# Filling the Q and K strips from on-chip memory instead of from copies in device memory

## The edit

The two copies in device memory are gone. Each strip is filled by three transfers straight out of `q_hl` or `k_hl` (8 partitions of the strip from 32 partitions of the source, 64 KB each), so twelve transfers for Q and twelve for K of each block. ScalarE issues those of Q, SyncE those of K. Both do it in steps 1 to 4 of the max half, three transfers a step. The splits of the next block wait until the transfers out of `q_hl` and `k_hl` have ended.

```diff
-            def store_hl(strips, t, src, stored):
-                for c in range(3):
-                    sp.dma_start(strips[:, 8 * c:8 * c + 8, :, :].rearrange("j r g n -> (r g) j n"),
-                                 t[:, src[c], :].bitcast(F32)).then_inc(stored, 16)
-
-            def store_q(b):
-                sp.wait_ge(q_split, 2 * b + 2)
-                if b > 0:
-                    sp.wait_ge(qk_loaded, STRIPS * b)
-                store_hl(q_dram, q_hl, (0, 0, 1), q_stored)
-
-            def store_k(b):
+            def load_k(b, j):
                 sp.wait_ge(k_split, 2 * b + 2)
-                store_hl(k_dram, k_hl, (0, 1, 0), k_stored)
...
+                if b >= 2:
+                    sp.wait_ge(soft_scored, UNITS * (b - 1))
+                for c, src in enumerate((0, 1, 0)):
+                    sp.dma_start(Ks[32 * j + 8 * c:32 * j + 8 * c + 8, b % 2, :, :].bitcast(F32),
+                                 k_hl[j:P:4, src, :].bitcast(F32)).then_inc(k_in[b % 2], 16)
...
                     if i == 1:
                         load_num(b - 1)
+                    if STRIPS_AT <= i < STRIPS_AT + 4:
+                        load_k(b + 1, i - STRIPS_AT)
                     if i == MT_STEPS[0] + 1:
                         load_m(b, 0)
...
-                if b + 2 < NB:
-                    store_q(b + 2)
-                    store_k(b + 2)
...
-            def load_qk(b, j):
-                if j == 0:
-                    act.wait_ge(q_stored, 48 * b + 48)
-                    act.wait_ge(k_stored, 48 * b + 48)
-                    if b >= 2:
-                        act.wait_ge(soft_scored, UNITS * (b - 1))
-                for strips, src in ((Qs, q_dram), (Ks, k_dram)):
-                    act.dma_start(strips[32 * j:32 * j + 24, b % 2, :, :].bitcast(F32), src[j]).then_inc(qk_loaded, 16)
...
+            def load_q(b, j):
+                act.wait_ge(q_split, 2 * b + 2)
+                if b >= 2:
+                    act.wait_ge(soft_scored, UNITS * (b - 1))
+                for c, src in enumerate((0, 0, 1)):
+                    act.dma_start(Qs[32 * j + 8 * c:32 * j + 8 * c + 8, b % 2, :, :].bitcast(F32),
+                                  q_hl[j:P:4, src, :].bitcast(F32)).then_inc(q_in[b % 2], 16)
...
             def split_k(b):
                 dve.wait_ge(k_ps_ready, b + 1)
                 if b > 0:
-                    dve.wait_ge(k_stored, 48 * b)
+                    dve.wait_ge(k_in[(b - 1) % 2], STRIPS * ((b - 1) // 2 + 1))
...
                 if n == max_order(b)[0]:
-                    pe.wait_ge(qk_loaded, STRIPS * (b + 1))
+                    pe.wait_ge(q_in[b % 2], STRIPS * (b // 2 + 1))
+                    pe.wait_ge(k_in[b % 2], STRIPS * (b // 2 + 1))
```

More of the change, by code:

```diff
@@ L162, in dram @@
             return nc.dram_tensor(name, shape, F32).ap()
-        q_dram = dram("q_dram", [4, 24, PL, BLK + 16])[:, :, :, 0:BLK]
-        k_dram = dram("k_dram", [4, 24, PL, BLK + 16])[:, :, :, 0:BLK]
         m_dram = dram("m_dram", [2, H // 2, BLK])
@@ L280, in build @@
         strips_set, ones_stored = sem("strips_set"), sem("ones_stored")
-        q_stored, k_stored, qk_loaded = sem("q_stored"), sem("k_stored"), sem("qk_loaded")
+        q_in, k_in = ([sem(f"{t}_in{i}") for i in range(2)] for t in "qk")
         max_scored, soft_scored, max_done = sem("max_scored"), sem("soft_scored"), sem("max_done")
@@ L305, in build @@
         WREC_DMAS = 16 * 3
-        STRIPS = 16 * 8
+        STRIPS = 16 * 12
         LN1, MIX = 3, 5
@@ L350, in after_tile @@
                     load_w(q + WB)
-            def store_hl(strips, t, src, stored):
-                for c in range(3):
-                    sp.dma_start(strips[:, 8 * c:8 * c + 8, :, :].rearrange("j r g n -> (r g) j n"),
-                                 t[:, src[c], :].bitcast(F32)).then_inc(stored, 16)
-            def store_q(b):
-                sp.wait_ge(q_split, 2 * b + 2)
-                if b > 0:
-                    sp.wait_ge(qk_loaded, STRIPS * b)
-                store_hl(q_dram, q_hl, (0, 0, 1), q_stored)
-            def store_k(b):
-                sp.wait_ge(k_split, 2 * b + 2)
-                store_hl(k_dram, k_hl, (0, 1, 0), k_stored)
[L367 to L370, removed]
+            def load_k(b, j):
+                sp.wait_ge(k_split, 2 * b + 2)
+                if b >= 2:
[3 more added lines that the diff above has]
+                                 k_hl[j:P:4, src, :].bitcast(F32)).then_inc(k_in[b % 2], 16)
             def store_m(b, side):
@@ L471, in _ @@
             load_x(1)
-            store_q(0)
-            store_k(0)
-            load_first_q()
+            for j in range(4):
+                load_k(0, j)
             sp.wait_ge(strips_set, 1)
@@ L478, in _ @@
             sp.dma_start(wrec[:, :, B2:REC], b2_rows[:, :].unsqueeze(1).broadcast_to((E, P, D))).then_inc(wrec_stored, 16)
-            store_q(1)
-            store_k(1)
+            for j in range(4):
+                load_k(1, j)
             sp.dma_start(wo_sb[:, :], wo).then_inc(wo_in, 16)
@@ L747, in max_half @@
                     for j in range(4):
-                        load_qk(1, j)
+                        load_q(1, j)
                     act.dma_start(wrec[:, :, 0:B1], w1).then_inc(wrec_stored, 16)
@@ L763, in max_half @@
                     if 0 < b < LAST and STRIPS_AT <= i < STRIPS_AT + 4:
-                        load_qk(b + 1, i - STRIPS_AT)
+                        load_q(b + 1, i - STRIPS_AT)
             def soft_half(b):
@@ L791, in _ @@
             take_xTf(3)
-            load_first_k()
+            for j in range(4):
+                load_q(0, j)
             clear_first()
@@ L989, in split_q @@
                 if b > 0:
-                    dve.wait_ge(q_stored, 48 * b)
+                    dve.wait_ge(q_in[(b - 1) % 2], STRIPS * ((b - 1) // 2 + 1))
                 nc.vector.tensor_scalar(q_hl[:, 0, :], b_ps, cols[:, 0:1], None, ALU.add).then_inc(q_split, 1)
@@ L1053, in norm_o @@
                 if g == 0:
-                    dve.wait_ge(q_stored, 48 * NB)
+                    dve.wait_ge(q_in[1], STRIPS * NB // 2)
                 nc.vector.reciprocal(rec_t[:, g, :, :], ps[:, :, :, HD]).then_inc(o_step, 1)
```

## The computation

```python
xn = layernorm(x)
q = (xn @ Wq + bq)                      # per head: 8 channels
k = ((xn @ Wk + bk) @ Wl + bl)
v = ((xn @ Wv + bv) @ Wl + bl)
attn = softmax(q @ k.T / sqrt(8))       # per sequence and head
a = (attn @ v) @ Wo + bo
logits = (xn @ gate_w + gate_b) / 0.9   # the best 2 of 8 experts, softmax over them
f = layernorm(sum over the 2 experts of gate * (gelu(xn @ w1 + b1) @ w2 + b2)) * ln_g + ln_b
out = x + a + f
```

## Where the time went without the edit

| what | before |
|---|---|
| median of 3 runs | 938.51 us (935.77 to 947.02) |
| time of the profiled execution | 942.74 us |
| its span | 941.0 us |
| TensorE matmul busy | 809.3 us (86%) |
| VectorE busy | 624.5 us (66%) |
| ScalarE busy | 493.5 us (52%) |
| granted TensorE clock, mean | 0.91 |
| moved by DMA | 159.49 MB, mean 169 GB/s |
| chain that ended last | PE 51%, DVE 18%, issue 13%, DMA 6%, POOL 5%, ACT 3%, SPq 2%, ACTq 1% |

### Its profile

The page is one execution under the profiler, slowest core; times in us unless marked ns, Lnnn a source line. Parts: engine busy times, 40 slices in busy tenths (PEclk is TensorE's granted clock), DMA queues, the critical chain, the costliest instruction groups (busy, mean ns, idle before and its releaser), DMA issues.

```text
span 941.0 us, 19766 instructions
## 1 busy us (share of the span) xinstructions
PE 809.3 (86%) x7149; PEld 583.5 (62%) x7149; DVE 624.5 (66%) x1238; ACT 493.5 (52%) x800; POOL 363.3 (39%) x368
## 2 busy tenths in 40 slices
PE   5678889888999899989989998998999999976874
PEld 4654675755857567675757666585775857554433
DVE  7875646866567655566656665664668877786683
ACT  4315557355665555636565564646556565632463
POOL 3274110056476002754505010103627072426754
PEclk9558999979999899999999999999999999995577
DMA  5779964846646457585655648375674857552122
GB/s 169 234 219 290 284 197 160 259 139 173 177 150 181 135 141 202 148 225 171 176 154 160 191 126 205 108 181 148 189 217 126 243 178 178 165 125 74 45 51 89
DMA packets 109822, 159.49 MB, mean 169 GB/s; under 512 B 20016, under 2 KB 60592, under 8 KB 109728
## 3 DMA queue, kind: packets, MB, share of 16 engines
q1 hardware_dynamic: 83120, 106.42, 39.3%
q10 hardware_dynamic: 18416, 35.02, 13.6%
q0 software_dynamic: 8192, 16.79, 6.3%
HBM read 94.87 MB, written 65.36 MB: 170 GB/s over the span
## 4 chain that ended last, share of the span: by engine, by line
PE 51%; DVE 18%; issue 13%; DMA 6%; POOL 5%; ACT 3%; SPq 2%; ACTq 1%; POOLq 0%; DVEq 0%
PE ab_ps L1465 14%; PE c_ps L1452 13%; PE ab_ps L1419 7%; DVE mx L1016 6%; POOL xs_dram L542 5%; PE s_ps L1406 3%; PE s_ps L1380 2%; PE ab_ps L1262 2%; DVE o_sb L1038 2%; DMA xs_dram<-prob 2%; PE ab_ps L1429 1%; PE ab_ps L1264 1%; PE ab_ps L1263 1%; PE ab_ps L1369 1%; PE c_ps L1380 1%
## 5 line engine op out<-in xcount | busy, mean ns | idle before, releaser
L728 ACT ACTIVATE prob<-s_ps 128x1024 f32<-128x1024 f32 x251 | 248.6, 1024 | 145.0 <-PE s_ps L1406 144.9
L1016 DVE TENSOR_REDUCE mx<-s_ps 128x4 f32<-128x1024 f32 x160 | 187.6, 1215 | 41.0 <-PE s_ps L1380 40.9
L721 ACT ACTIVATE h<-c_ps,w_buf 128x256 f32<-128x256 f32 x340 | 136.5, 471 | 148.5 <-PE c_ps L1452 148.3
L1452 PE MATMUL c_ps<-xgT,w_buf 128*128 128x256 f32 x680 | 168.7, 392 | 28.0 <-issue 15.8
L1465 PE MATMUL ab_ps<-w_all,h 128*128 x1360 | 176.3, 285 | 10.5 <-DVE mT L1024 5.6
L1465 PEld LDWEIGHTS ab_ps<-w_all,h 128*128 128x128 f32 x1360 | 164.6, 198 | 18.3 <-issue 16.4
L1452 PEld LDWEIGHTS c_ps<-xgT,w_buf 128*128 128x128 f32 x680 | 125.1, 194 | 50.6 <-issue 21.9
L1419 PE MATMUL ab_ps<-prob,V 128*16 128x256 f32 x2048 | 148.0, 410 | 8.1 <-ACT prob L728 3.9
L542 POOL DMA_INDIRECT xs_dram<-xn,dest x128 | 123.9, 968 | 53.7 <-issue 37.6
L558 POOL DMA_INDIRECT yg<-y_dram,dest x128 | 122.8, 959 | 42.6 <-issue 37.2
L570 POOL TENSOR_TENSOR num<-num,rden 128x512 f32<-128x512 f32 x15 | 19.1, 1271 | 292.4 <-DMA rden<-r_dram 292.4
(11 more groups left out here) (172 smaller groups left out, 864.9 us busy)
## 6 DMA issues: line engine op xcount, KB each, us to landing
w_buf<-wrec SPq DMA_DIRECT2D x85, 322.0 KB, 4.7
q_dram<-q_hl SPq DMA_DIRECT2D x48, 256.0 KB
k_dram<-k_hl SPq DMA_DIRECT2D x48, 256.0 KB, 2.7
Ks<-k_dram ACTq DMA_DIRECT2D x64, 192.0 KB
Qs<-q_dram ACTq DMA_DIRECT2D x60, 192.0 KB
xg<-xs_dram SPq DMA_DIRECT2D x85, 128.0 KB, 4.2
y_dram<-ysb SPq DMA_DIRECT2D x85, 128.0 KB
xs_dram<-yg ACTq DMA_DIRECT2D x10, 512.0 KB, 6.9
```

The source lines that it names most:

```text
L721: nc.scalar.activation(h[:, q % 2, c, :], c_ps[:, c // 2, c % 2 * TS:(c % 2 + 1) * TS], ACT.Gelu, bias=w_buf[:, q % WB, B1 + c:B1 + c + 1] ...
L728: nc.scalar.activation(prob[:, n % PSLOTS], soft_banks(b, n), ACT.Exp, scale=SCALE).then_inc(exp_done, 1)
L1016: nc.vector.tensor_reduce(mx[:, 2 * s:2 * s + 2, 4 * g + j:4 * g + j + 2].rearrange("p u j -> p j u"), banks.rearrange("p j (u k) -> p j u ...
L1452: last = nc.tensor.matmul(c_ps[:, c // 2, c % 2 * TS:(c % 2 + 1) * TS], w_buf[:, q % WB, c * P:(c + 1) * P], xgT[:, q % 2, :], start=True, ...
```

## On the chip

The kernel now needs 5.0% more time.

The changed kernel took 990.36 us (median of 4 runs, 978.29 to 994.63), the kernel before beside it 937.15 us: 1.050 times as long, 95% interval 1.040 to 1.061. The change makes the kernel about 50 us slower.

What follows compares the result with a forecast made beforehand. TensorE and VectorE were taken to set the pace in the steady blocks, with transfers mostly off the path. 5 us gained at the start and 4 us of added waits sum to -1 us: 937 us, range 920 to 966.

Steps and rivals of the forecast that it cites:

- A gain of 5 us at the start: Start of the kernel: with no stores of the third block's Q and K to wait for, ScalarE issues loads sooner; 5 us gained.
- 0.6 us per issue: Max half, steps 1 to 4: each strip transfer takes 0.6 us to issue, 7.2 us in all on SyncE.
- ScalarE's third issue in a step is free: Max half: ScalarE's issuing grows from 1.54 to 1.8 us a step, covered by 3.64 us idle before its next GELU.
- SyncE runs 3 to 5 us late by step 4: Max half: of SyncE's 7.2 us of added issuing, 3 to 5 us remain as lag, the rest falling into slack.
- The last K strips land some 3 us after the issue, for 0.3 us of wait a block, 4 us in all: Start of the soft half: strips land near 482, just about in time; 0.3 us wait in each of 13 blocks, 4 us.
- The strongest way to slower: Later blocks: 0.9 us an issue, SyncE's lag up 3.6 us, about 2.5 us in 13 blocks, 971 us; slower by over 2%: 0.25.
- the fewer bytes bring no gain: Steady blocks: most of the removed traffic is off the path; transfers stand on the chain almost only in the first 110 us.

## Review

### Why the prediction was wrong

It forecast 937 us, 920 to 966, with no change the likeliest; measured was 990.36 us. The main cause: each of the new transfers writes eight neighbouring SBUF partitions, and so moves slowly; most of what this costs does not show as TensorE waiting for the strips. The strips of the first block ran at 70 GB/s with half of the DMA engines busy. Taking the bytes away shows it: with the first two blocks sent through memory as before, the kernel took 973.16 us, and with half the bytes in each later transfer besides, at the same number of issues in the same places, 940.08 us, a ratio of 1.000 to the kernel before. Spreading the eight rows over 32 partitions, with all transfers kept, doubled the rate to 148 to 161 GB/s and gave 960.66 us; the 24 us that stay with spread rows are not explained.

The step that failed: the prediction counted a new transfer by its issue and by the moment its own strip is needed. What a slow transfer holds up for others it put at nothing, and for the first two blocks it had no term for the transfers at all. By step:

- **A gain of 5 us at the start**, since ScalarE no longer waits for stores of the third block: wrong. The start lost 18 us instead. The prediction priced the wait that went and not the transfers that came: 24 of 64 KB in a burst in each of the first two blocks. One block's would take 22 us at 70 GB/s (an estimate). The store of the first row of maxima, queued behind twelve of them and with a 2 MB weight load under way, landed after 13.3 us instead of 1.5; a like store with only the weight load under way took 6.3 us in the kernel before. Sent through memory again, the two blocks gave 17 us back. Nor were the 5 us there to be had: with the third block's stores gone and half the bytes in its direct transfers, the second max half's first GELU started 1.4 us ahead of the kernel before (94.84 against 96.22), and the next soft half 0.2 us ahead (133.46 against 133.70).
- **0.6 us per issue**: right in size. Three issues took 2.00 us on SyncE and 1.92 on ScalarE.
- **ScalarE's third issue in a step is free**: right in the block read. It idled 4.80 us before the next GELU where it idled 3.87 in the same step before.
- **SyncE runs 3 to 5 us late by step 4**: right, 4.6 us in the block read.
- **The last K strips land some 3 us after the issue, for 0.3 us of wait a block, 4 us in all**: right for this wait, and wrong as the whole price of the later blocks. The strips landed 3.5 us after the last issue in the block read. With the first two blocks through memory, TensorE's waits for strips came to 5.2 us in all. Yet halving the bytes gave 33 us back (973.16 less 940.08). Of the 42 us between the two profiled executions, 29 lie in the max halves, in which the strips are loaded beside other transfers, and 12 in the soft halves, where two took 5.8 us more each while the granted clock was 0.73 and 0.70 against 1.00 and 0.95. With half the bytes, other transfers landed sooner too: the loads of gathered tiles after a median of 2.7 us instead of 3.8. That transfers queued behind the strips are held up showed most when all twelve K issues were moved ahead of the load of the softmax denominators: VectorE then waited 70.5 us for this load instead of 5.3, and the kernel took 1027.79 us. Which held-up transfer costs how much in the changed kernel stays open.
- **The strongest way to slower**, strips landing after TensorE wants them, 2.5 us a block, 971 us: near the 973.16 us of the run without the loss at the start by luck. An issue took 0.67 us and not the 0.9 it assumed, and TensorE waited 5.2 us for strips and not 32.

That the fewer bytes bring no gain was rightly called; what was missed is that where a transfer writes changed its rate, here by a factor of 2.5, and that a slow one can hold up others.

### What to carry to other kernels

Before a round trip through memory is replaced by direct transfers, count the partitions that each new transfer writes and which ones: transfers of 64 KB into eight neighbours at a time were slower here than a store to memory and a load from it, and they hold up what is queued behind them. If a strip's layout is free, spread the rows of one transfer over the partitions. And an issuing engine on the chain of waits doesn't prove that issuing is the cost: keep the issues and shrink the transfers, and see whether the time stays.

### What the runs showed of the hardware

- A transfer from 32 partitions into 8 neighbouring ones kept about 8 of 16 DMA engines busy at 8.2 GB/s each; into 8 partitions at a stride of four, 7 to 8 engines at about 21 GB/s each. The number of engines stayed, the rate of each changed by 2.5.
- A store of 16 KB landed after 13.3 us behind twelve such transfers in its queue with a 2 MB load under way, after 6.3 us with that load alone, after 1.5 us with neither.
- ScalarE's issues of strip transfers took a median of 0.62 us each and as much as 2.96 us (the run with the first two blocks through memory).
